# Attention blocks of a fused attention and mixture kernel: the group on the whole array placed between the scores and the products with the values

## The diff under test

Within a block the calls for the whole-array group come right after the second `max_scores`, ahead of `times_v`, `denominators` and `shift`, which keep their order. Nothing else is changed; the order of work on the other engines stays as it was.

```diff
--- before.py
+++ after.py
@@ -1039,20 +1039,6 @@
                             scores(b, p, s + 1, first)
                             if known(last, pb):
                                 max_scores(b, pb, mb)
-                            if s > 0:
-                                times_v(b, s - 2)
-                                times_v(b, s - 1)
-                            elif not first:
-                                times_v(b - 1, 62)
-                                times_v(b - 1, 63)
-                            if t == SHIFT_AT or t in SUM_AT:
-                                pe.wait_ge(exp_done, b * 64 + (s + 2))
-                            if t == 5:
-                                denominators(b, 2 * p)
-                            elif t == 1 and not (first and p == 0):
-                                denominators(b, 2 * p - 1) if p else denominators(b - 1, 7)
-                            if t == SHIFT_AT and known(last, p + 1):
-                                shift(b, p + 1)
                             if 0 <= t - PROJ_AT < 4 and known(last, p + 2):
                                 c = t - PROJ_AT
                                 take_aux(b, pj_free, 16, 4 * (p + 2) + c + 1)
@@ -1072,6 +1058,20 @@
                                 k = V_FIRST_AT[p, t]
                                 take_aux(b, v_free, 8, 8 + k + 1)
                                 v_group(k, 0, aux[:, :])
+                            if s > 0:
+                                times_v(b, s - 2)
+                                times_v(b, s - 1)
+                            elif not first:
+                                times_v(b - 1, 62)
+                                times_v(b - 1, 63)
+                            if t == SHIFT_AT or t in SUM_AT:
+                                pe.wait_ge(exp_done, b * 64 + (s + 2))
+                            if t == 5:
+                                denominators(b, 2 * p)
+                            elif t == 1 and not (first and p == 0):
+                                denominators(b, 2 * p - 1) if p else denominators(b - 1, 7)
+                            if t == SHIFT_AT and known(last, p + 1):
+                                shift(b, p + 1)
                 batches(pe, one)
                 times_v(NB - 1, 62)
                 times_v(NB - 1, 63)
```

## The computation

```python
xn = _layernorm(x)
qk = (xn @ W_qk + b_qk).reshape(b, s, 8, 64, 2); q, k = qk[..., 0], qk[..., 1]
v = (xn @ W_v + b_v).reshape(b, s, 8, 64)
attn = softmax(einsum('bihd,bjhd->bhij', q, k) * 64 ** -0.5)
o = einsum('bhij,bjhd->bihd', attn, v).reshape(b, s, 512)
s = (_layernorm(o @ W_out + b_out, ln_gamma, ln_beta) + xn) * 2 ** -0.5
g = silu(moe(xn))          # 8 experts of 256, the best 2 of each token
out = x + s * g
```

## Where the time went without the edit

| | before |
|---|---|
| median of 3 runs | 1971.28 us |
| the profiled execution's own time | 1971.34 us |
| its span in the profile | 1969.4 us |
| TensorE matmul busy | 1762.6 us, 90% |
| VectorE busy | 1269.6 us, 64% |
| ScalarE busy | 928.8 us, 47% |
| GpSimd busy | 1497.5 us, 76% |
| mean granted clock of TensorE | 0.956 of full |

### One profiled run, no edit

The page is one execution under the profiler, slowest core; times in us unless marked ns, Lnnn a source line. Parts: engine busy times, 40 slices in busy tenths (PEclk is TensorE's granted clock), DMA queues, the critical chain, the costliest instruction groups (busy, mean ns, idle before and its releaser), DMA issues. The chain is left out here.

```text
span 1969.4 us, 35153 instructions
## 1 busy us (share of the span) xinstructions
PE 1762.6 (90%) x10549; PEld 1056.5 (54%) x10550; DVE 1269.6 (64%) x2059; ACT 928.8 (47%) x1480; POOL 1497.5 (76%) x904
## 2 busy tenths in 40 slices
PE   6669999999999999999999999999999958888840
PEld 6535555555555555555555555555555447777730
DVE  6665666666666666666666666666667236666658
ACT  4314554455445445544554444455445425555544
POOL 2148997898889879978997898789878935666643
PEclk9659999999999999999999999999999979999975
DMA  9110000000000000000000000000000023333346
GB/s 270 37 41 7 9 9 12 20 9 6 15 20 11 13 16 11 9 12 19 10 7 13 20 10 15 5 20 9 2 12 1 1 61 112 112 112 112 108 119 185
DMA packets 119907, 78.37 MB, mean 40 GB/s; under 512 B 10954, under 2 KB 113762, under 8 KB 119538
## 3 DMA queue, kind: packets, MB, share of 16 engines
q1 hardware_dynamic: 99760, 50.87, 9.4%
q0 software_dynamic: 8704, 17.91, 2.7%
q10 hardware_dynamic: 11332, 7.97, 1.3%
HBM read 44.37 MB, written 32.09 MB: 39 GB/s over the span
## 5 line engine op out<-in xcount | busy, mean ns | idle before, releaser
L714 POOL TENSOR_TENSOR psum<-psum,probs 128x1024 f32<-128x1024 f32 x384 | 913.1, 2378 | 135.3 <-ACT probs L756 114.2
L813 DVE TENSOR_REDUCE mx<-mxb 128x2 f32<-128x1024 f32 x512 | 622.8, 1216 | 475.0 <-PE mxb L926 474.9
L756 ACT ACTIVATE probs<-st 128x1024 f32<-128x1024 f32 x512 | 500.2, 1023 | 342.3 <-PE st L978 333.0
L992 PE MATMUL ov<-probs,V 128*64 128x512 f32 x2048 | 496.3, 605 | 2.9 <-ACT o_raw L763 2.9
L854 DVE RECIPROCAL rsum<-rsum 128x128 f32<-128x128 f32 x256 | 239.1, 938 | 41.6 <-ACT rsum L769 41.6
L926 PE MATMUL mxb<-kh,qh 64*128 64x512 f32 x1024 | 235.3, 455 | 22.0 <-DVE mx L813 18.0
L992 PEld LDWEIGHTS ov<-probs,V 128*64 128x64 f32 x2048 | 124.4, 136 | 240.5 <-issue 215.5
L976 PE MATMUL st<-qh,kh 64*128 64x512 f32 x1024 | 207.4, 400 | 23.6 <-DVE mrow L825 23.6
L1206 POOL DMA_INDIRECT y_scratch<-ys,xs x136 | 132.5, 974 | 123.2 <-DVE ys L1366 98.0
L976 PE MATMUL st<-qh,kl 64*128 64x512 f32 x1024 | 202.8, 391 | 0.0
L978 PE MATMUL st<-mT,ones_k 64*128 64x512 f32 x1024 | 202.3, 390 | 0.0
(11 more groups left out here) (214 smaller groups left out, 2364.9 us busy)
## 6 DMA issues: line engine op xcount, KB each, us to landing
xs<-slot_scratch SPq DMA_DIRECT2D x136, 64.5 KB, 1.8
r<-y_scratch SPq DMA_DIRECT2D x32, 256.0 KB, 3.3
xin<-in_L_attn_x SPq DMA_DIRECT2D x8, 512.0 KB, 5.1
xn_scratch<-xnorm ACTq DMA_DIRECT2D x8, 512.0 KB, 5.7
xb<-xn_scratch SPq DMA_DIRECT2D x8, 512.0 KB, 4.1
att_scratch<-y SPq DMA_DIRECT2D x8, 512.0 KB, 3.2
yq<-att_scratch SPq DMA_DIRECT2D x16, 256.0 KB, 3.0
xnq<-xn_scratch SPq DMA_DIRECT2D x16, 256.0 KB, 3.4
```

The costliest lines, as they stand in the source:

```text
L714: nc.gpsimd.tensor_tensor(psum8[:, u % 2, :], a0, probs[:, (8 * u + kt) % NP, :], ALU.add).then_inc(acc_done, 1)
L756: nc.scalar.activation(probs[:, s % NP, :], st[:, s % 2, :, :], ACT.Exp, scale=SCALE).then_inc(exp_done, 1)
L813: nc.vector.tensor_reduce(mx[:, :, m // 2, m % 2], mxb[:, :, :], AX.X, ALU.max).then_inc(mx_free, 1)
L992: last = pe.matmul(ov[head(j), :], V[:, kt, c0:c0 + DH], probs[:, s % NP, half(j)], start=(kt == 0), stop=(kt == NKT - 1))
```

## On the chip

Run time went up by 0.76%.

The changed kernel takes 1985.88 us, the median of 4 runs (1984.94 to 1987.45), against 1970.54 us for the kernel before in the same comparison: a ratio of 1.0076, 95% interval 1.0063 to 1.0089, so 15.3 us slower.

What follows compares the result with a forecast made beforehand. The prediction took TensorE to bound the kernel in the attention stage. It added 7 us of waits for `aux` and 3 us for the division to 1971, giving 1981 us, and predicted 1980 us, range 1964 to 1998.

Steps and rivals of the forecast that it cites:

- wait for `aux`: At the whole-array group, now asking about 2.50 us into a block: 0.05 us stall in each of about 140 blocks, 7 us.
- wait for the division: At a batch's start, output projection waits for GpSimd: 0.4 us, 0.5 with handing over, in 7 batches, 3 us.
- TensorE bounds the stage and the change removes no work: Attention stage: TensorE is busy nearly all the time, its instructions hardly wait, and the change removes none of them.
- A block changes form three times in either order, so I expect nothing from that term: TensorE's order within a block: steps between array forms cost 0.32 us against 0.23, but their number stays, so nothing.
- The way to the other side: Cheaper form changes save 0.07 us in each of 256 blocks, stalls hidden behind draining scores: 1953 us; chance of faster 0.15.

## Afterwards

### Why the prediction had the direction right and its terms wrong

Each batch has 32 blocks, 8 (t=0 to 7) for each of its 4 pairs of heads; the blocks t=6 also hold a small transpose of the maxima. In nearly every block one group of matmuls uses the whole 128 by 128 array and writes the single PSUM buffer `aux`; the form of an instruction is the rows and columns of the array that it uses. The cause of the 15.3 us: the new order puts the products with the values between the transpose and the whole-array group in the 22 blocks t=6 that have such a group, makes TensorE wait at 7 batch starts for GpSimd's division, whose result the output projection reads, and makes the other blocks slightly longer. With the group put back at its old place in just these two kinds of block, 11.2 of the 15.3 us came back. By blocks of the two traces:

| term | forecast, us | found, us | how |
|---|---|---|---|
| wait for `aux` behind VectorE | 7 | 1.8 | step from the last maxima to the group, beyond 0.318 us, in 22 blocks t=6; none elsewhere |
| wait for the division | 3 | 5.7 | growth of the first block in 7 batches; the waits listed there are 5.4 |
| one more change of array form at t=6 | 0 | 4.3 | the rest of the 6.1 by which the 22 blocks grew |
| all other blocks | 0 | 1.9 | about 0.5 longer per batch in the 26 other blocks with a group, less 1.5 in one block of the last batch and 0.5 in the blocks of pair 3 without a group |
| sum | 10 | 13.7 | the profiled spans differ by 14.0, the medians by 15.3 |

The last term is the least certain: the block that is 1.5 us shorter in the last batch is not shorter in the traces with the group put back at the batch starts.

- **TensorE bounds the stage and the change removes no work: right.** The clock stayed (0.956 and 0.957), the busy time rose by 8.2 of 1762.6 us, and every term is in how far apart TensorE's instructions start.
- **"A block changes form three times in either order, so I expect nothing from that term": this is the step that failed.** It holds for most blocks. At t=6, though, the transpose of the maxima used to stand next to the whole-array group and to be followed by it after 0.03 us (0.11 before the output projection); with the products with the values between them the block changes form a fourth time, and the transpose alone takes a step of 0.21 us. The kernel before shows that step too, in the blocks t=6 of pair 3, which have no group. With the group put back in these blocks alone the kernel got back 6.4 us of the 15.3. With the group placed between the two products with the values, which adds one change of form to nearly every block, it took 2010.97 us, 25 more than the changed kernel, at 0.15 us per ordinary block. The Trainium skill, in "TensorEngine Tiling (Array Packing)", Key Properties, says that changing the tiling mode drains TensorE; by that rule each added change costs something, and the traces agree, with 0.15 to 0.19 us for one more change.
- **A wait of 0.05 us for `aux` in about 140 blocks, 7 us: the mechanism exists, but only at t=6.** The deadline was read rightly: VectorE is through 2.41 to 2.51 us after the block's start, and TensorE can go on to the group about 2.50 us after. But TensorE took 0.32 us from its last maxima to the instruction of another form behind them before the change too, with nothing to wait for; where VectorE's release came within that step, 0.10 us ahead of the group's start, the step was 0.33 us. Only at t=6 does VectorE finish late enough to push the start, by 0.08 us on average. With `aux` read out early by ScalarE and VectorE, on TensorE's new order, this step fell from 0.40 to 0.32 us in pairs 1 and 2, the steps in the other blocks did not move, and the kernel took 1982.5 us against the changed kernel's 1985.88.
- **The wait for the division, 3 us: right in kind, too small.** It was priced from the start of one batch, 0.4 us and 0.5 with handing over; seven of those are 3.5, which was put down as 3. Over the seven batches it ran from 0.4 to 1.5 us. With the group put back in the first block of each batch alone, the wait was gone from the trace and the kernel took 1978.15 us, 8.7 over the kernel before.
- **The way to the other side, a cheaper change of form in the new order, did not happen.** Its 1953 us also lay outside the stated range of 1964 to 1998. With the group put back both at t=6 and in the first block of each batch, and moved everywhere else, the kernel is still 4.1 us slower than before (ratio 1.0021, interval 1.0012 to 1.0031): the new order is a little dearer in itself. In the changed kernel the 26 ordinary blocks with a group are 0.48 us longer per batch, 0.12 ahead of the last maxima, 0.15 in the step behind them and 0.21 behind that. It is not the wait for `aux`, since reading `aux` early did not touch it; what it is stays open.

The predicted 1980 us, one less than its own sum, was 6 us low, inside the range. That it came so near owes something to luck: the wait for `aux` was put some 5 us too high, and the wait for the division, the change of form at t=6 and the other blocks were put 3, 4 and 2 us too low.

### What to carry to other kernels

Before moving a group of matmuls, write down the array form of each neighbour in every kind of block, the rare ones too: here a small transpose was nearly free next to a group that seems to share its form (0.03 to 0.11 us), and took 0.21 us once something of another form stood between them. Where a wait is only met at a deadline, look at the step that the engine takes at that point anyway; here a release that came within that step of 0.32 us cost 0.01 us at most. And price a wait for an engine that runs late from all its occurrences, not from one.

### What the runs showed of the hardware

- One more change of array form costs 0.15 us in a block with a projection (5.27 us in the changed kernel, 5.42 with the group between the two products with the values) and 0.17 us in the blocks with the transpose of the maxima (two more, 5.29 before and 5.62 in that same run), at a granted clock of 0.99 in this stage.
- A 128 by 16 transpose that follows the half-column products and is followed by a whole-array matmul holds TensorE for 0.03 us before a part of V and 0.11 us before the output projection; alone between products and maxima it holds it for 0.21 us.
- The busy time of TensorE rose by 8 us (1762.6 to 1770.9) with the same 10,549 matmuls, and to 1802.2 us with the group between the two products with the values. So a good part of what a change of form costs is counted as busy and is in no list of waits.
